# Edges batched six tiles apart, edge values in one run, stacked means, and an overlapped end of the x columns in a one-core graph network kernel

## The diff under test

- A batch takes three tiles that lie six apart (t, t+6, t+12) instead of three neighbours, so that the ranks, the bucket one-hots and the starts of the groups are laid out with the three tiles outermost, in runs of 150 columns. The last, broadcast matmul takes 128 rows of weights instead of 44, the added ones zero.
- The three parts of an edge tile lie in planes of different pitch (64, 66, 68), so that the fp32 values fill one run per partition and are loaded in one run. The column of ones moves from the second part to the third, and the adding matmuls of the first two parts are 64 columns wide instead of 65.
- After the last chunk, x's last columns use two buffers in SBUF and PSUM; the last chunk's own column joins them. The row loads of the second stage no longer wait for them.
- In the last stage the high and low part of a column's means are made before the transpose and transposed as one block of 128 rows, against weights stacked twice: two products of 128 rows in place of three of 64. ScalarE alone copies them out of PSUM, and VectorE splits four columns at a time. Only half of the means is made before the first split.

```diff
+PITCH = [FEAT + 2 * h for h in range(3)]
+PLANE_AT = CT * PITCH[1]
+EDGE_COLS = 2 * PLANE_AT + CT * PITCH[2]
...
-        attr_buf = [edge_sb(f"attr_buf{a}", [P, 3, CT, PLANE]) for a in range(TURN)]
+        attr_buf = [edge_sb(f"attr_buf{a}", [P, EDGE_COLS]) for a in range(TURN)]
...
-        first_b = edge_sb("first_b", [P, CB, E1], BF16)
+        first_b = edge_sb("first_b", [P, BUCKETS, CB], BF16)
...
+        def plane(a, h):
+            return attr_buf[a][:, h * PLANE_AT:h * PLANE_AT + CT * PITCH[h]].rearrange("p (t f) -> p t f", f=PITCH[h])
+
+
+        def parts(a, t):
+            halves = attr_buf[a][:, :].bitcast(BF16)
+            return bass.AP(halves.tensor, 2 * t * FEAT + 1,
+                           [list(halves.ap[0]), [2 * (PLANE_AT + 2 * t), 3], [2, PLANE]])
...
+        mean_parts = [sb(f"mean_parts{b}", [P, 2 * 2, 2, FEAT], F32R) for b in range(2)]
+
+        aggt = [sb(f"aggt{b}", [P, NW], F32R) for b in range(2)]
...
-                sp.dma_start(attr_buf[a][:, 0, :, 0:FEAT],
-                             attr_main[:, bass.ds(c * (CT * FEAT), CT * FEAT)].rearrange("p (t f) -> p t f", f=FEAT)
+                sp.dma_start(attr_buf[a][:, 0:CT * FEAT], attr_main[:, bass.ds(c * (CT * FEAT), CT * FEAT)]
                              ).then_inc(s_attr[a], 16)
...
-            sp.wait_ge(s_pre, COLS + 1)
             sp.wait_ge(s_zero_super, 2 * 16)
             for s in range(CB):
...
             super_turn(0)
-            sp.dma_start(w1e_raw, w1[DIM:DIM + FEAT, :]).then_inc(s_w2, 16)
+            sp.wait_ge(s_pre, COLS + 1)
+            for half in range(2):
+                sp.dma_start(w1e_raw[half * FEAT:(half + 1) * FEAT, :], w1[DIM:DIM + FEAT, :]).then_inc(s_w2, 16)
...
+            def save_xt(d, b=0, others=0):
                 act.wait_ge(s_xt_p, d + 1)
-                act.wait_ge(s_pre_p, d + 1)
-                nc.scalar.copy(xt[:, :, :], xt_p.rearrange("p (k n) -> p k n", n=NP)).then_inc(s_xt, 1)
-
-            def save_pre(d):
+                act.wait_ge(s_pre_p, d + (1 - others))
+                nc.scalar.copy(xt[b][:, :, :], xt_p[b].rearrange("p (k n) -> p k n", n=NP)).then_inc(s_xt, 1)
...
-            save_pre(COLS - X_LAST - 1)
-            for d in range(COLS - X_LAST, COLS):
-                save_xt(d)
-                save_pre(d)
+
+            for n in range(X_LAST):
+                d = COLS - X_LAST + n
+                save_xt(d, (n + 1) % 2, others=1)
+                save_pre(d - 1, n % 2)
+            save_pre(COLS - 1, X_LAST % 2)
...
-            def first_layer_x(d):
+            def first_layer_x(d, b=0, others=0):
                 pe.wait_ge(s_xt, d + 1)
-                pe.wait_ge(s_pre, d + 1)
+                pe.wait_ge(s_pre, d + (1 - others))
                 for k in range(KH):
                     for c in range(KX):
-                        last = nc.tensor.matmul(pre_p[:, k * NP:(k + 1) * NP], w1x[:, c, k * P:(k + 1) * P],
-                                                xt[:, c, :], start=(c == 0), stop=(c == KX - 1))
+                        last = nc.tensor.matmul(pre_p[b][:, k * NP:(k + 1) * NP], w1x[:, c, k * P:(k + 1) * P],
+                                                xt[b][:, c, :], start=(c == 0), stop=(c == KX - 1))
                 last.then_inc(s_pre_p, 1)
...
             def rank(c):
-                rows = rank_p.rearrange("p (n t) -> p n t", t=BT)
-                hots = in_bucket[:, bass.ds(c * BIN, BIN)].rearrange("p (n t) -> p n t", t=BT)
-                nc.tensor.matmul(rank_p, tri[:, :], in_bucket[:, bass.ds(c * BIN, BIN)], start=True, stop=False)
-                for earlier in range(1, BT):
-                    nc.tensor.matmul(rows[:, :, earlier:BT], ones[:, :], hots[:, :, 0:BT - earlier],
+                hots = in_bucket[:, bass.ds(c * BIN, BIN)]
+                nc.tensor.matmul(rank_p, tri[:, :], hots, start=True, stop=False)
+                for t in range(1, BT):
+                    nc.tensor.matmul(rank_p[:, t * TILE_BIN:BIN], ones[:, :], hots[:, 0:(BT - t) * TILE_BIN],
                                      start=False, stop=False)
-                begin = first_b[0:CHUNKS, :, 0:BUCKETS].rearrange("c s b -> c b s").unsqueeze(3).to_broadcast(
-                    [CHUNKS, BUCKETS, CB, BT])
-                nc.tensor.matmul(rank_p.rearrange("p (b s t) -> p b s t", s=CB, t=BT),
-                                 group_size[0:CHUNKS, bass.ds(c, 1)].to_broadcast([CHUNKS, P]), begin,
+                begin = first_b[:, :, :].rearrange("c b s -> c (b s)").unsqueeze(1).to_broadcast([P, BT, TILE_BIN])
+                nc.tensor.matmul(rank_p.rearrange("p (t n) -> p t n", t=BT),
+                                 group_size[:, bass.ds(c, 1)].to_broadcast([P, P]), begin,
                                  start=False, stop=True).then_inc(s_rank_p, 1)
 
             def sort_batch(c, a, s):
                 pe.wait_ge(s_perm, c * CB + (s + 1))
                 pe.wait_ge(s_pay, c * CB + (s + 1))
-                if s * BT % HALF_T == 0:
-                    pe.wait_ge(s_low, c * 2 + (s * BT // HALF_T + 1))
-                parts = attr_buf[a][:, :, :, :].bitcast(BF16).rearrange("p h t (f w) -> p h t f w", w=2)
+                if s % HALF_S == 0:
+                    pe.wait_ge(s_low, c * 2 + (s // HALF_S + 1))
                 for r in range(SLOTS):
                     for t in range(BT):
                         places = perm[s][:, t, r * P:(r + 1) * P]
                         last = nc.tensor.matmul(slot_p[s % PSUM_BUFS][r].rearrange("p (h f) -> p h f", f=PLANE), places,
-                                                parts[:, :, s * BT + t, :, 1], start=(t == 0 and r % 2 == 0),
+                                                parts(a, t * CB + s), start=(t == 0 and r % 2 == 0),
...
-                first_layer_x(c + X_FIRST)
+                if alone:
+                    first_layer_x(c + X_FIRST)
...
-            chunk(CHUNKS - 1, TURNS, 1, ranks=False)
-            for d in range(CHUNKS, CHUNKS + X_LAST):
-                pe.wait_ge(s_x[d % TURN], d // TURN * 32 + 32)
-                transpose_x(d + X_FIRST, x_stage[d % TURN][0:NP, :])
-                first_layer_x(d + X_FIRST)
+            chunk(CHUNKS - 1, TURNS, 1, ranks=False, alone=False)
+
+            pe.wait_ge(s_pay, BATCHES - 2 + PSUM_FREE)
+            pe.sem_inc(s_added, SUP_FREE)
+            for n in range(X_LAST):
+                d = COLS - X_LAST + n
+                a = (d - X_FIRST) % TURN
+                pe.wait_ge(s_x[a], (d - X_FIRST) // TURN * 32 + 32)
+                transpose_x(d, x_stage[a][0:NP, :], (n + 1) % 2)
+                first_layer_x(d - 1, n % 2, others=min(n, 1))
+            first_layer_x(COLS - 1, X_LAST % 2, others=1)
...
-            pe.sem_inc(s_added, SUP_FREE)
...
-                            for part in range(3):
-                                last = nc.tensor.matmul(ps[:, bass.ds(at[k] + h * 512, ROW)],
+                            for part, width in ((0, FEAT), (1, FEAT), (2, ROW)):
+                                last = nc.tensor.matmul(ps[:, bass.ds(at[k] + h * 512, width)],
                                                         onehot[k % HOT_BUFS][:, r, h * P:(h + 1) * P],
-                                                        sup[k][:, r, part * PLANE:part * PLANE + ROW],
+                                                        sup[k][:, r, part * PLANE:part * PLANE + width],
...
             def transpose_means(g, b):
-                pe.wait_ge(s_aggt_lo, g + 1)
+                if g >= 2:
+                    pe.wait_ge(s_aggt, g - 1)
+                pe.wait_ge(s_mean_lo, g // 2 + 1)
                 for c in range(2):
-                    at = (g * 2 + c) * FEAT
-                    last = nc.tensor.transpose(aggt_p[b][:, c * NP:(c + 1) * NP], means[0:NP, at:at + FEAT],
-                                               ident[0:NP, 0:NP])
+                    both = mean_parts[g // 2 % 2][0:NP, g % 2 * 2 + c, :, :].rearrange("p s f -> p (s f)")
+                    last = nc.tensor.transpose(aggt_p[b][:, c * NP:(c + 1) * NP], both.bitcast(F32), ident[0:NP, 0:NP])
                 last.then_inc(s_aggt_p, 1)
 
             def first_layer_edges(g, b):
-                pe.wait_ge(s_aggt_lo, g + 3)
+                pe.wait_ge(s_aggt, g + 1)
                 if g == 1:
                     pe.wait_ge(s_agg, 6)
                 pe.wait_ge(s_hsum, g * 2 + 2)
                 for k in range(KH):
                     at = k // 2 * 512 + k % 2 * NW
-                    for w_part, part in ((0, 0), (1, 0), (0, 1)):
-                        last = nc.tensor.matmul(h_p[b][:, at:at + NW], w1er[w_part][:, k * P:(k + 1) * P],
-                                                aggt[b][part][:, :], start=(w_part == part == 0), stop=(part == 1))
+                    nc.tensor.matmul(h_p[b][:, at:at + NW], w1er[0][:, k * P:(k + 1) * P], aggt[b][:, :],
+                                     start=True, stop=False)
```

(126 more changed lines are left out.)

47 lines of the change are left out of this document (17 added, 30 removed).

## What the kernel has to compute

```python
# x [6250, 256], src [100000], edge_attr [100000, 64], W1 [448, 512], W2 [512, 256]
sums = segment_sum(edge_attr, src, num_segments=6250)
counts = segment_sum(ones, src, num_segments=6250)
agg = sums / maximum(counts, 1.0)[:, None]
h = relu(concatenate([x, agg, u_expanded], axis=1) @ W1 + b1)
x = layernorm(x + h @ W2 + b2, axis=-1)
```

## Baseline

| what | before |
| --- | --- |
| measured time, median of 3 runs | 860.8 us (860.69 to 861.09) |
| profiled execution: its time | 860.31 us |
| profiled execution: its span | 858.5 us |
| TensorE busy | 784.6 us, 91% |
| VectorE busy | 714.6 us, 83% |
| ScalarE busy | 490.4 us, 57% |
| GpSimd busy | 408.7 us, 48% |
| DMA packets, and those under 512 B | 169534, 111428 |
| last lone first layer of x on TensorE | from 479.92 us, for 2.06 us |
| first adding matmul of the second stage | 488.46 us |
| last adding matmul of the second stage | 719.1 us |
| first edge matmul of the last stage | 726.09 us |

### Profiler output for the unedited kernel

One profiled execution on the slowest core, in us unless ns is written; L12 is line 12 of the kernel. 1 busy time (PEld: TensorE's weight loads), 2 busy tenths in 40 slices (PEclk: granted clock), 3 DMA queues, 4 the chain that ended last, 5 costly groups with the idle time before them and its releaser, 6 DMA issues.

```text
span 858.5 us, 32413 instructions
## 1 busy us (share of the span) xinstructions
PE 784.6 (91%) x11466; PEld 731.8 (85%) x11467; DVE 714.6 (83%) x2347; ACT 490.4 (57%) x998; POOL 408.7 (48%) x403
## 2 busy tenths in 40 slices
PE   4799988999999999999999678989888987999996
PEld 3588878999999999999999578989888986999995
DVE  8899979999999989998994278888888886577785
ACT  1254654665666566655666345555554552687775
POOL 3075755677777776777676020000010000778783
PEclk9999999999999999999999999999999998899998
DMA  9366875666766777667764489999997770011111
GB/s 199 122 197 170 188 183 167 194 198 191 214 209 190 199 213 211 190 194 211 214 177 159 142 274 278 279 284 279 283 275 217 231 228 14 25 49 61 48 61 61
DMA packets 169534, 156.17 MB, mean 182 GB/s; under 512 B 111428, under 2 KB 151493, under 8 KB 169370
## 3 DMA queue, kind: packets, MB, share of 16 engines
q1 hardware_dynamic: 152602, 102.20, 43.5%
q0 software_dynamic: 16896, 53.54, 19.0%
HBM read 95.34 MB, written 60.37 MB: 181 GB/s over the span
## 4 chain that ended last, share of the span: by engine, by line
PE 80%; DVE 10%; DMA 3%; issue 3%; ACT 1%; SPq 1%; ACTq 0%; DVEq 0%; POOL 0%; POOLq 0%
PE ps L797 29%; PE ps L854 22%; PE ps L730 9%; PE ps L906 8%; PE ps L890 5%; DVE perm L1058 3%; DVE onehot L1153 2%; PE ps L784 1%; DMA where_d<-where 1%; PE ps L780 1%; PE ps L721 1%; PE ps L747 1%; DVE attr_buf L973 1%; DVE attr_buf L966 1%; PE ps L778 1%
## 5 line engine op out<-in xcount | busy, mean ns | idle before, releaser
L551 POOL DMA_INDIRECT sorted_rows<-payload,idx x264 | 298.9, 1132 | 165.0 <-ACT payload L599 86.6
L797 PE MATMUL ps<-attr_buf,perm 128*128 128x198 bf16 x3168 | 308.8, 255 | 2.0 <-ACT payload L599 0.8
L599 ACT CAST payload<-ps 128x792 bf16<-128x792 f32 x264 | 213.7, 832 | 163.5 <-PE ps L797 156.4
L797 PEld LDWEIGHTS ps<-attr_buf,perm 128*128 128x128 bf16 x3168 | 289.9, 97 | 15.5 <-issue 13.5
L1058 DVE TENSOR_SCALAR perm<-place_of,pos 128x512 bf16<-128x512 int16 x792 | 246.5, 369 | 16.6 <-PE ps L797 15.2
L1153 DVE TENSOR_SCALAR onehot<-node_of,sup 128x256 bf16<-128x256 int16 x903 | 194.4, 286 | 60.1 <-PE ps L854 28.3
L854 PE MATMUL ps<-sup,onehot 128*128 128x65 bf16 x6192 | 202.1, 194 | 32.1 <-DVE onehot L1153 25.3
L854 PEld LDWEIGHTS ps<-sup,onehot 128*128 128x128 bf16 x6192 | 199.6, 98 | 34.8 <-issue 34.6
L655 ACT ACTIVATE apart<-node_of,sup 128x256 bf16<-128x256 int16 x129 | 65.5, 508 | 109.2 <-PE ps L854 104.0
L578 POOL TENSOR_TENSOR h_low<-pre,h_high 128x500 fp32r<-128x500 f32 x50 | 62.2, 1262 | 113.9 <-ACT pre L679 113.8
L730 PE MATMUL ps<-xt,w1x 128*128 128x125 f32 x800 | 100.3, 279 | 4.7 <-ACT xt L604 4.7
(11 more groups left out here) (145 smaller groups left out, 664.6 us busy)
## 6 DMA issues: line engine op xcount, KB each, us to landing
sup<-sorted_rows SPq DMA_DIRECT2D x129, 396.0 KB, 4.1
attr_buf<-in_edge_attr SPq DMA_DIRECT2D x43, 576.0 KB, 4.9
xs<-in_x SPq DMA_DIRECT2D x10, 560.0 KB
out<-z SPq DMA_DIRECT2D x25, 224.0 KB
x_stage<-in_x SPq DMA_DIRECT2D x47, 112.0 KB
sorted_rows<-payload,idx POOLq DMA_INDIRECT x264
pre<-jump_d SPq DMA_DIRECT2D x1, 1560.0 KB, 10.4
pre<-first_d SPq DMA_DIRECT2D x1, 780.0 KB, 7.2
```

The lines of the kernel that those rows point to most:

```text
L551: pool.indirect_dma_start(out=sorted_rows, out_offset=bass.IndirectOffsetOnAxis(ap=idx[:, n:n + 1], axis=0), in_=payload[s][:, :], in_offs ...
L599: nc.scalar.copy(payload[s][:, :].rearrange("p (r w) -> p r w", w=PART), slots_p[s % PSUM_BUFS]).then_inc(s_pay, 1)
L797: last = nc.tensor.matmul(slot_p[s % PSUM_BUFS][r].rearrange("p (h f) -> p h f", f=PLANE), places, parts[:, :, s * BT + t, :, 1], start=(t ...
```

## Expected

The prediction took TensorE to bound all three long stages (sorting, adding, the last two layers). Its terms, 9 + 5 + 1 + 10.5 = 25.5 us off 860.8 us, gave about 835.5 us, 8 times in 10 between 825 and 848.

## Measured

Faster: a run takes 4.1% less time than it did.

| what | before | after |
| --- | --- | --- |
| measured time, median of 8 runs | 860.64 us (858.49 to 862.09) | 824.54 us (822.88 to 827.25) |
| ratio, with its 95% interval | | 0.9586 [0.9571, 0.9602] |
| span of the profiled execution | 858.5 us | 821.1 us |
| DMA packets under 512 B | 111428 | 11477 |
| last sorting matmul ends | 469.33 us | 452.14 us |

The kernel became 36.1 us faster. The two traces split their 37.4 us of span by stage: sorting 17.2 us less, the hand-over to the second stage 7.7 us less (19.1 to 11.5 us), the second stage 4.9 us less (230.7 to 225.8 us), the last stage 7.7 us less (139.4 to 131.7 us).

The account below looks back on a forecast made before the run.

Parts of the forecast that it names:

- A chunk of sorting would be 0.3 us shorter, in 33 chunks, 9 us in all: Sorting: shifted and broadcast rank matmuls in long runs take 0.19 us per part, 0.3 us less a chunk, 9 us.
- VectorE sets the first eleven chunks, so nothing is gained there: Sorting: VectorE, still looking up row numbers, sets the first eleven of 44 chunks; only some 33 gain.
- The edge loads in one run only relieve queues: Sorting: one run per partition only relieves queues; VectorE waited about 8 us for edge loads, mostly behind TensorE.
- The hand-over gives 5 us: Between sorting and adding: sooner row loads and x's last four columns overlapped in two buffers give back about 5 us.
- The narrower adding matmuls give 1 us: Second stage: one column fewer in two of three adding matmuls gives 1 us.
- The last stage gives 10.5 us, 8 us of it in its steps: Last stage: eight edge-layer matmuls replace twelve; 0.33 us a step for 25 steps, 8 us, plus 2.5 us at its start.
- an earlier start: Last stage: half of the means are made before the first split, so it starts 2.5 us earlier.
- the chain from z to its store and back to the same buffer: Last stage: the chain through VectorE, ScalarE and the store takes about 9.1 us for two steps, limiting the gain.
- comparisons in runs of 6 that lose VectorE's fast rate: Sorting, slower case: bucket comparisons and edge-value splits lose the fast rate, VectorE sets every chunk, about 870 us; chance 0.05.

## Afterwards

### Why the prediction was right in direction and a little too careful

The forecast was 835.5 us, between 825 and 848 us, from 860.8 us; measured were 824.5 us, 0.5 us below the range. The main cause of the outcome is the ranks in long runs: with the batches six tiles apart and the ranks laid out for it, and nothing else changed, the kernel took 847.25 us, 13.5 us of the whole 36.1 us, and its sorting ended 14.7 us sooner, of 17.2 us. The other stages gave 7.7 us, 4.9 us and 7.7 us of span. The forecast had 9, 5, 1 and 10.5 us for the four: three terms were too small by 8.2, 2.7 and 3.9 us, and one too large by 2.8 us, so that the total came as near as it did partly by luck.

- **A chunk of sorting would be 0.3 us shorter, in 33 chunks, 9 us in all: right mechanism, mis-sized.** (0.3 us in 33 chunks is 9.9 us.) The forecast priced the two shifted rank matmuls and the broadcast one by the chain of waits, where they took 0.32 and 0.36 us and shrank to 0.19 us each, 0.30 us together. That view goes by modelled ends. From the start of the first rank matmul to the start of the first sorting one TensorE was held for 0.96 us before and 0.57 us after, so the layout was worth 0.39 us a chunk. The chunk shrank by 0.43 us, from 9.57 to about 9.14 us, in 31 chunks: 13.3 us. The 0.04 us that are left are in the 48 sorting matmuls, 4.40 us before and 4.36 us after by their starts; what makes them shorter was not isolated.
- **VectorE sets the first eleven chunks, so nothing is gained there: wrong.** By the twelfth chunk the changed kernel was 3.9 us ahead; 0.7 us of this it had before the first chunk. With the ranks' layout alone it was 1.6 us, in a trace in which VectorE's wait for an edge load was 2.1 us shorter.
- **The edge loads in one run only relieve queues: wrong, by about 2.5 us.** With the edge values put back into equal planes and loaded in pieces of 256 bytes, the kernel took 826.99 us; VectorE waited 2.7 us for an edge load between 75 and 165 us, against 0.9 us in the changed kernel, at most 0.2 us in four others with the one-run load, and 4.2 us before. By the traces the size is less sure than the medians make it: 1.2 to 3.5 us at the twelfth chunk, against those five kernels. The forecast read these waits as lying behind TensorE, but in the first eleven chunks VectorE is what the others wait for. The Trainium skill, "DMA: Bandwidth & Descriptors", section "Specifications", gives 512 bytes as the least transfer for line rate. The traces agree in sign: packets under 512 bytes fell from 111,428 to 11,477, and the DMA engines' busy share between 100 and 440 us from 0.71 to 0.65 while they moved 205 GB/s instead of 198 GB/s.
- **The hand-over gives 5 us: right mechanism, too small.** It gave 7.7 us. The forecast took the load's 2.99 us and the issue behind the last column, and too little for the three lone columns, each of which kept TensorE waiting 1.35 us for ScalarE and did not overlap. With the loads alone put back behind the last column the kernel took 827.51 us: in that kernel's trace the overlapped columns still give 4.7 us, and 2.9 us are missing, which the sooner loads are worth. Its second stage was 1.5 us longer as well, all in the first turn of matmuls, where the clock was at 1.2 GHz for 6.8 us; TensorE had stood idle for 2.1 us when it fell.
- **The narrower adding matmuls give 1 us: mis-sized by a factor of four.** The second stage lost 4.9 us. With all at 65 columns again it took 230.9 us instead of 225.8 us, but only 4.0 to 4.1 us of this, in the turns of 384 matmuls after the first, are the width's. The other 0.8 us are in the first turn, 20.08 us before and 19.28 us after; the clock was at 1.2 GHz for two stretches of 3.4 us in it before, and for none after. The forecast took a column for 0.42 ns; from 65 to 64 columns a matmul lost 1.2 ns, and a turn came 0.3 us sooner. By the formula of the Trainium skill, "TensorE: Matmul & The Clock Gate", section "Back-to-back issue gap", for the gap of an isolated matmul, one column would be worth 0.42 ns (an estimate from its N / 2.4 + 2.5 ns); the trace does not agree at this width.
- **The last stage gives 10.5 us, 8 us of it in its steps: right in what would bound it, too high.** It gave 7.7 us: 2.1 us of an earlier start (forecast 2.5 us; from the end of the adding to the end of the first second layer it was 17.4 us before and 15.3 us after) and 5.6 us in the steps. The earlier start is not only the halved means and the shorter layer: the mean granted clock was 0.60 between 726 and 737 us before, and 0.58 for a shorter stretch, 695 to 701 us, after; how much of the 2.1 us this makes was not tried. TensorE's edge layer fell further than forecast, from 1.59 to 0.95 us, but a step only from 4.80 to 4.58 us. As forecast, the chain from z to its store and back to the same buffer took over: 9.00 us for two steps (forecast 9.1 us). The forecast didn't follow its own bound: 9.1 us for two steps is 4.55 us a step, 0.27 us under 4.82 us and not 0.33 us, so 6.8 us in 25 steps. With a third buffer for z that wait went, a step took 4.45 us and the kernel 820.16 us. Waits of TensorE for GpSimd's low parts of the hidden values, 6.3 us in all, remained even then; what they cost was not tried.

The way in which the forecast saw the kernel end slower, comparisons in runs of 6 that lose VectorE's fast rate, did not come about: such a comparison of 396 elements a partition took 261 ns in the mean, against 257 ns in runs of 18, and an edge split took 0.75 us in both kernels.

### What to carry to other kernels

Where TensorE sets the pace of a stage, look at small matmuls with broken runs or broadcasts in their operands or output: compare each with a contiguous one of as many columns, as here 0.36 us with 0.19 us, and choose the order of the work so that the runs become long. Price them from start to start, not by their ends: here that was 0.39 us a chunk instead of 0.30 us. When matmuls are taken out of a balanced loop, add up the other loops first (buffer, store, the slowest helper engine), for they take over at once: of 0.64 us freed here a step kept 0.22 us. A wait for a transfer that looks harmless over the whole kernel can cost most of its length in the stretch in which the waiting engine leads. Before a difference between two stages is put down to the change, compare the granted clock in them.

### What the runs showed of the hardware

- A rank matmul of 450 bf16 columns took 0.36 us with a three-fold broadcast innermost in its moving operand, and 0.19 us with the broadcast outermost in runs of 150, although it then used 128 rows of weights instead of 44. Its output was written in order in both. Two shifted ones of 450 columns together took 0.32 us with runs of one and two elements in operand and output, and 0.19 us with runs of 150 and 300. From start to start the whole group, with the contiguous one, took 0.96 and 0.57 us.
- Adding matmuls at the full clock cost the same at 65 and 66 columns (12.31 us for 384), and 1.2 ns less each at 64, in a loop in which VectorE is then level with TensorE.
- The granted clock fell to its lower level, 1.2 GHz, at the start of the last stage in both kernels, from 724.51 to 734.75 us before and from 693.25 to 700.08 us after. TensorE stood idle from 720.54 to 723.99 us and from 690.82 to 694.71 us. At that level a layer of 12 edge matmuls took 2.9 us, and 1.59 us at the higher one.
- VectorE's splits of the means, which read SBUF alone, took very different times next to GpSimd. In the changed kernel (duration min/median/max in ns; first the copy, then the subtraction):

```profile
L1242 DVE CAST mean_parts<-means x13: 212/285/1346, 693.9 to 794.7; 125x256 fp32r<-125x256 f32 x12, 125x128 fp32r<-125x128 f32 x1
```

```profile
L1244 DVE TENSOR_TENSOR mean_parts<-means,mean_parts x13: 426/843/1378, 694.2 to 795.0; 125x256 fp32r<-125x256 f32 x12, 125x128 fp32r<-125x128 f32 x1
```

Before, the same subtraction, of 64x250 instead of 125x256, had one operand in PSUM and hardly varied:

```profile
L1199 DVE TENSOR_TENSOR aggt_low<-ps,aggt_high x25: 398/400/411, 725.6 to 841.2; 64x250 fp32r<-64x250 f32 x25
```

At 694.23 us, with GpSimd idle, the new subtraction took 0.43 us; at 702.64 us, next to GpSimd, 1.38 us. The Trainium skill, "SBUF — State Buffer", section "Who interferes with whom", says that VectorE with two SBUF inputs, or copying in a two-port mode, shares a locked port with GpSimd; these rows agree. What this costs the last stage was not measured by itself.
